# Attention inside a three-stage kernel: the transfers that build the stacked operands are issued by part, not by head

## What was changed

The 12 stacking transfers of a quarter are the same, but their order is by part: first high-high of all four heads, then low-high, then high-low. The queue used to wait for the keys' low part and the queries' low part ahead of the first transfer. Now it waits for the two high parts ahead of the first, for the keys' low part ahead of the fifth, and for the queries' low part ahead of the ninth. The four swaps still stand between the sixth and the seventh. ScalarE's rounding of the keys (`k_hi`) moves from slot 4 to slot 3, which puts it ahead of the exponential of slot 4. On GpSimd the sine product and the sum of the keys move from slot 3 to 2 and the keys' low part from slot 5 to 4.

```diff
+PIECES = [(r, h) for r in range(3) for h in range(4)]
...
-                def stack(q, heads):
-                    if 0 in heads:
-                        sp.wait_ge(k_lo_ready, q + 1)
-                        wait_taken(sp, ("qk", q, 0))
-                        need(sp, score_ready, NB * (q - HC + 1))
-                    for h in heads:
-                        rows = slice(L * h, L * (h + 1))
-                        for r, (k_part, q_part) in enumerate(((K_HI, Q_HI), (K_LO, Q_HI), (K_HI, Q_LO))):
-                            sp.dma_start(stacks[q % HC][L * r:L * (r + 1), :, h, :].bitcast(F32),
-                                         parts[q % 2][rows, k_part:q_part + 1:q_part - k_part, :].bitcast(F32))\
-                                .then_inc(stack_in[q % HC], 16)
+                def stack(q, pieces):
+                    for r, h in pieces:
+                        k_part, q_part = ((K_HI, Q_HI), (K_LO, Q_HI), (K_HI, Q_LO))[r]
+                        if (r, h) == (0, 0):
+                            sp.wait_ge(k_hi_ready, q + 1)
+                            sp.wait_ge(q_hi_ready, q + 1)
+                            need(sp, score_ready, NB * (q - HC + 1))
+                        if (r, h) == (1, 0):
+                            sp.wait_ge(k_lo_ready, q + 1)
+                        if (r, h) == (2, 0):
+                            wait_taken(sp, ("qk", q, 0))
+                        sp.dma_start(stacks[q % HC][L * r:L * (r + 1), :, h, :].bitcast(F32),
+                                     parts[q % 2][L * h:L * (h + 1), k_part:q_part + 1:q_part - k_part, :].bitcast(F32))\
+                            .then_inc(stack_in[q % HC], 16)
...
-                        stack(q + AHEAD, (0, 1))
+                        stack(q + AHEAD, PIECES[:6])
                     if in_quarter(q + AHEAD + 1):
                         swap_pairs(q + AHEAD + 1)
                     if in_quarter(q + AHEAD):
-                        stack(q + AHEAD, (2, 3))
+                        stack(q + AHEAD, PIECES[6:])
...
-                    if s == 4 and in_quarter(q + AHEAD):
+                    if s == 3 and in_quarter(q + AHEAD):
                         k_hi(q + AHEAD)
...
-                        elif s == 3:
+                        elif s == 2:
                             k_sin(q + AHEAD)
                             k_add(q + AHEAD)
-                        elif s == 5:
+                        elif s == 4:
                             k_lo(q + AHEAD)
```

## What the kernel has to compute

```python
x = x + 0.5 * _L0_ffn_ref(_layernorm(x), ...)      # mixture of 64 experts, first pass
x = x + _L0_attn_ref(_layernorm(x), ...)           # the change acts here
x = x + 0.5 * _L0_ffn_ref(_layernorm(x), ...)      # second pass

# in _L0_attn_ref: x is 16 batches x 512 tokens x 256, H = 16 heads, L = 32 latent columns
q_lat = q @ q2l_w.T + q2l_b
k_lat = k @ kv2l_w.T + kv2l_b
v_lat = v @ kv2l_w.T + kv2l_b
q_lat = q_lat * cos + _rotate_half(q_lat) * sin
k_lat = k_lat * cos + _rotate_half(k_lat) * sin
q_for_k = q_lat @ wqk_w.T + wqk_b
att = jnp.einsum('bhql,bhkl->bhqk', q_for_k, k_lat) * L ** (-0.5)
att = softmax(where(causal, att, -inf))
y_lat = jnp.einsum('bhqk,bhkl->bhql', att, v_lat)
```

## Baseline

| | |
|---|---|
| time, median of 3 | 3665.89 us |
| the profiled execution's own time | 3659.52 us |
| its span | 3657.7 us |
| busy: PE / DVE / ACT / POOL | 93% / 48% / 34% / 39% |
| stacking transfers | 768, 128 KB each, median 2.4 us from issue to landing |
| PE busy between 1700 and 1900 us (attention) | 181.48 of 200 us, granted clock 0.95 |

### One profiled run, no edit

One profiled execution on the slowest core, in us unless ns is written; L12 is line 12 of the kernel. 1 busy time (PEld: TensorE's weight loads), 2 busy tenths in 40 slices (PEclk: granted clock), 3 DMA queues, 4 the chain that ended last, 5 costly groups with the idle time before them and its releaser, 6 DMA issues. The chain is left out here.

```text
span 3657.7 us, 58614 instructions
## 1 busy us (share of the span) xinstructions
PE 3410.6 (93%) x21064; PEld 2881.5 (79%) x21064; DVE 1749.3 (48%) x5879; ACT 1241.3 (34%) x2158; POOL 1416.3 (39%) x1459
## 2 busy tenths in 40 slices
PE   7999999999999579899899899969999999999998
PEld 6888889999999446566566666648888889999998
DVE  5555532323332257777767667645555433232332
ACT  3333311111111135555555555543333311111111
POOL 0000025545554356665656556520000045555553
PEclk9999999999999789999999999979999999999999
DMA  3222267888877255555555555542222278888884
GB/s 118 75 77 73 77 213 259 266 261 268 268 254 245 57 126 148 146 139 151 150 136 140 147 135 143 136 131 78 78 77 74 67 274 268 264 265 263 268 268 138
DMA packets 270752, 614.57 MB, mean 168 GB/s; under 512 B 55792, under 2 KB 178736, under 8 KB 253360
## 3 DMA queue, kind: packets, MB, share of 16 engines
q1 hardware_dynamic: 233136, 553.71, 47.1%
q0 software_dynamic: 37376, 57.71, 8.2%
HBM read 404.02 MB, written 71.99 MB: 130 GB/s over the span
## 5 line engine op out<-in xcount | busy, mean ns | idle before, releaser
L548 PE MATMUL d_up<-d_e_xT,d_held_w 128*128 128x160 f32 x6144 | 866.4, 299 | 1.3 <-ACT d_e_xT L675 1.3
L548 PEld LDWEIGHTS d_up<-d_e_xT,d_held_w 128*128 128x128 f32 x6144 | 842.6, 190 | 3.3 <-issue 2.2
L412 POOL TENSOR_TENSOR d_e_unused<-d_e_unused 128x1 f32<-128x1 f32 x192 | 51.0, 266 | 1533.0 <-DVE d_cum_idx L829 986.0
L1595 DVE CUSTOM_DVE_ANT_0 at_ring<-at_ring,at_mask 128x512 f32<-128x512 f32 (+3 forms) x1024 | 491.6, 510 | 286.2 <-PE at_ring L1279 284.9
L880 DVE TENSOR_TENSOR d_e_hT<-d_up,d_e_silu 128x480 f32<-128x480 f32 x256 | 168.3, 657 | 864.8 <-ACT d_e_silu L684 864.8
L558 PE MATMUL d_down<-d_e_hT,d_held_w 128*128 128x160 f32 x3072 | 440.6, 300 | 6.1 <-DVE d_e_hT L880 2.0
L558 PEld LDWEIGHTS d_down<-d_e_hT,d_held_w 128*128 128x128 f32 x3072 | 423.3, 190 | 12.8 <-issue 12.8
L1431 ACT ACTIVATE at_prob<-at_score 128x512 f32<-128x512 f32 (+1 forms) x704 | 374.5, 561 | 132.8 <-PE at_score L1326 128.6
L1279 PE MATMUL at_ring<-at_stacks 96*128 96x512 f32 (+3 forms) x1024 | 324.9, 372 | 98.5 <-DMA at_stacks<-at_parts 73.9
L684 ACT ACTIVATE d_e_silu<-d_up 128x480 f32<-128x480 f32 x256 | 146.0, 570 | 761.4 <-PE d_up L548 761.4
L1279 PEld LDWEIGHTS at_ring<-at_stacks 96*128 96x128 f32 x1024 | 192.5, 206 | 261.8 <-DMA at_stacks<-at_parts 87.6
(11 more groups left out here) (203 smaller groups left out, 5161.3 us busy)
## 6 DMA issues: line engine op xcount, KB each, us to landing
d_held_w<-in_experts SPq DMA_DIRECT2D x128, 2304.0 KB, 9.9
at_stacks<-at_parts SPq DMA_DIRECT2D x768, 128.0 KB, 2.4
xtab<-d_xln SPq DMA_DIRECT2D x32, 512.0 KB, 3.4
at_rot_ks<-at_lat_k SPq DMA_DIRECT2D x128, 128.0 KB, 2.2
at_rot_qs<-at_lat_q SPq DMA_DIRECT2D x128, 128.0 KB, 2.1
d_xin<-in_x SPq DMA_DIRECT2D x16, 512.0 KB, 5.3
d_xres<-in_x SPq DMA_DIRECT2D x16, 512.0 KB, 4.6
x<-d_xout SPq DMA_DIRECT2D x16, 512.0 KB, 3.1
```

What stands on the lines that cost most here:

```text
L548: last = pe.matmul(dst[:, j * CAP:(j + 1) * CAP], e_w1[k][:, c, o:o + P], e_xT[:, c, k, :], start=(c == 0), stop=(c == CC - 1))
L1595: last = dve.tensor_tensor_reduce(w[:, j * width:(j + 1) * width], w[:, j * width:(j + 1) * width], mask[:, BLK - width:BLK], -1.0, 3.0e38 ...
```

## Forecast, written ahead of the run

In attention TensorE was taken as nearly full but losing 62.0 us in 37 waits for stacking, on a loop through SyncE's queue. Taking 37 x 0.73 = 27 us off 3665.9 gave 3639 us, range 3617 to 3663 us.

## Timing with the edit

The kernel now needs 0.71% less time.

The kernel takes 3640.55 us, the median of 5 runs (3631.02 to 3642.75); the kernel before takes 3665.39 us over its 5 runs. The ratio is 0.9929 (95% interval 0.9916 to 0.9942), a saving of 25 us. The profiled execution after is the quickest of the five, 3631.02 us, so the spans of the two profiles lie 28.4 us apart (3657.7 and 3629.3).

What follows compares the result with a forecast made beforehand.

Steps and rivals of the forecast that it cites:

- The loop: Attention: TensorE's first row-maximum matmul waits for stacking; it holds back qk product and transpose, which release shift, then next stacking.
- The sum of the pauses: TensorE's waits for stacking transfers: 37 pauses, 62.0 us in all, each shortened by 0.73 us, giving 27 us.
- swaps, second half and landing: Later stages of a quarter's stacking in SyncE's queue: all were to come 0.73 us earlier.
- The slow clock: TensorE in attention: fewer long pauses may save a little more of slow clock; left out of the sum, no size given.
- The moves on GpSimd: GpSimd's keys' work named one slot earlier: changes nothing, as nothing stands between old and new places in its order.
- The keys' rounding ahead of an exponential: ScalarE: rounding holds slot 4's exponential while awaiting rotated keys, 33 times for 85.4 us before; expected harmless.
- the risk that it would delay the exponentials: ScalarE: delayed exponential holds scores and queries' rounding, 0.5 us in most of 64 quarters; about 3690 us; slower, chance 0.08.
- The order by part: SyncE's stacking: first transfers need only high parts; the queries' low part is asked for at the ninth, long after.

## Looking back

### Why the prediction was right in its total, and where a step was off

The main cause of the saving is the earlier start of the stacking transfers, the ones that lay the parts of keys and queries in `stacks`. SyncE's queue used to wait for VectorE's low part of the queries, which only four of the 12 transfers need: 38.8 us in 53 waits, which are gone after the change. Ahead of them in the queue stand the two transfers of the shift (the row maxima); from one shift to the next is a period, one quarter's turn. Without this wait, stacking starts 1.43 us after the shift's start instead of 2.03 us (means of the first 60 of 63 periods, from the timelines), the mean of all 63 periods falls from 1097.86 / 63 = 17.43 us to 1077.84 / 63 = 17.11 us, and the kernel from 3665.4 to 3640.6 us. With only the waits put back ahead of the first transfer, the rest of the change in place, the kernel took 3670.1 us. So the wait is the cause, and not what came with it.

**The loop.** The prediction said that the queue's work lies on a loop: the last stacking transfer lands, TensorE's first row-maximum matmul goes on, behind it the qk product and the transpose, then the shift, then the next stacking. Right. An unrelated transfer of 0.6 us in the queue ahead of the stacking put the time at 3669.8 us, and the same transfer behind it at 3643.4 us. One place in the queue is on the loop, and the other, behind the last stacking transfer, is free.

**The sum of the pauses.** The prediction took the queue's mean wait, 0.73 us, off each of 37 pauses of TensorE for stacking transfers, 27 us. This term was mis-sized. The pauses fell by 18.8 us (73.9 to 55.1), and part of this is the profile's luck: in the three variants that kept the early start (the keys' rounding back in its old slot, the extra transfer behind the stacking, the order by head) they were 62.0, 62.8 and 64.3 us, 10 to 12 us less than before. One error is that 12 of the 37 pauses were shorter than 0.73 us (0.22 to 0.71 us): with these counted at their own length the sum is 23.6 us. Another is that swaps, second half and landing do not all come 0.73 us earlier: the last stacking transfer of a quarter had been issued 12.85 us after the shift's start before and 12.32 us after the change, 0.53 us earlier. The third is in taking the mean wait of the queue for the quarters in which TensorE pauses (here too, means of the first 60 periods). In every fourth period, which holds 70% of the pauses' time (2.54 of 3.63 us in four periods), stacking started 1.91 us after the shift before and 1.44 us after, 0.47 us earlier, and the pause there fell from 2.54 to 2.10 us, 0.44 us. In the two periods that follow, the queue stood longest (stacking started 2.09 and 2.13 us after the shift), and there TensorE had next to no pause that could shrink, 0.21 and 0.29 us. In the last of the four the pauses were short, and fell from 0.59 to 0.22 us.

**The slow clock.** The prediction said that fewer long pauses may save a little of slow clock, and left that out of its sum; it is the other large part. Between the first and the 64th shift TensorE was busy 8.0 us less in the same 5992 matmuls. Busy time by stretch around the pause before the matmul at 1811.52 us, in the kernel before (the columns as in the other windows: TensorE's busy time is the first after the length, the granted clock the third from the end), shows how a pause costs twice:

```profile
1803.00:1808.00 5.00, 5.00 (x45) 3.26 (x45) 4.07 (x14) 3.82 (x8) 1.75 (x3) 1.00 0.70 199
1808.00:1811.50 3.50, 1.25 (x12) 0.69 (x6) 2.16 (x6) 2.28 (x5) 3.25 (x3) 0.95 0.88 218
1811.50:1813.80 2.30, 2.28 (x3) 0.97 (x4) 0.76 (x2) 0.63 (x1) 2.02 (x3) 0.50 0.41 144
1813.80:1817.00 3.20, 2.96 (x21) 1.85 (x20) 2.48 (x12) 1.56 (x3) 1.10 (x1) 0.88 0.56 169
```

TensorE was busy 1.25 of 3.5 us, and then the granted clock was 0.50, the lower of its two levels (1.2 GHz instead of 2.4), for the 2.3 us in which the row maximum and the qk product run. Both stand on the loop. The two matmuls of the qk product took 1.91 us there. One period earlier, behind a pause of 0.96 us and at a granted clock of 1.00, the same two took 1.02 us (kernel before: start, duration, engine, operation):

```profile
1795.37 1.02 PE L1296 MATMUL at_ring<-at_rot_q,at_qk_w 128*128 128x512 f32 x2
...
1812.12 1.91 PE L1296 MATMUL at_ring<-at_rot_q,at_qk_w 128*128 128x512 f32 x2
```

With an extra 0.6 us transfer in the queue ahead of the stacking, TensorE was busy 9.7 us longer than with it behind, and the kernels differ in nothing but the place of that transfer; so this term comes with the pauses, and the removal of the wait takes part of it away. The Trainium skill, in "TensorE: Matmul & The Clock Gate", Part 1, says that "the default state is throttled, and activity releases the throttle"; the clock of 0.50 behind the pause agrees.

The size of this term differs from profile to profile. Between the first and the 64th shift, TensorE was busy 986.5, 990.2, 992.8 and 996.8 us in the four profiles with the early start (the full change and the three variants that kept it), and 994.6, 1002.6 and 1003.6 us in the three with the late start (the kernel before, the extra transfer ahead, the waits put back). It was not busy for 91.3, 95.9, 95.3 and 98.6 us against 103.3, 113.0 and 107.8 us. In the means that is 8.6 us of slow matmuls and 12.7 us of idle time, close to what the first pair of profiles gives.

Nor does all of the pauses' fall reach the total. Between the first and the 64th shift they fell by 15.0 us (58.2 to 43.2), and all of TensorE's idle time there by 12.0 us; the other 3 us came back as other waits.

So the loop was right, but the total came out as close as it did (3639 us forecast, 3640.6 us measured) by luck: one term was too large and one was missing, and the two errors nearly cancel. In the two profiles, 12 us less of idle time and 8 us less of slow matmuls between the first and the 64th shift, and 3.6 us in the run-in, make 23.6 us of the profiles' difference. The other 4.7 us lie in untouched code, and the medians differ by 25 us.

**The moves on GpSimd.** The prediction said that naming the keys' sine product, sum and low part one slot earlier changes nothing, since GpSimd's order stays. Right: the list of its instructions is the same in both kernels, operation by operation.

**The keys' rounding ahead of an exponential.** The prediction said that this move on ScalarE is harmless. It is not what saves the time, and the risk that it would delay the exponentials enough to make the kernel slower did not come true: TensorE's waits for ScalarE's exponentials between the first and the 64th shift were 18.1 us before and 18.6 us after. With the rounding back in its old slot the kernel took 3644.4 us, ratio 0.9944 (0.9927 to 0.9962) beside 0.9929 (0.9916 to 0.9942) with it moved: no difference shown either way.

**The order by part.** The prediction saw the low part asked for at the ninth transfer, long after it is there. True, but the third transfer is late enough: with the order by head and the three waits each ahead of the first transfer that needs it, the kernel took 3647.5 us, ratio 0.9955 (0.9939 to 0.997). The third transfer's turn comes 1.5 + 1.3 = 2.8 us after the shift's start (the start of the stacking in this variant, 1.47 us, and two issues of 0.65 us, six taking 3.88 us), and the low part is there after 1.96 us in the mean and 2.4 us at most. Whether the order brings the last few us is open.

### What to carry to other kernels

When an in-order queue serves a loop, put each wait in front of the first transfer that needs it, not in front of the group; a wait of 0.6 us a turn was worth 25 us here. To find out whether a queue is on the loop, put a dummy transfer at each of two places: the place where it costs time is on the loop, and the other has slack. When you size such a gain, use the wait as it is in those turns in which the bottleneck engine pauses, and add what TensorE's slow clock behind each pause costs.

### What the runs showed of the hardware

The slow clock was some two fifths of the gain between the first and the 64th shift (8.0 of 20.0 us). Behind the pause of 2.27 us in that kernel the clock was 0.50 at once. Behind the one of 2.65 us in the kernel after (up to 1596.49) it fell later, from 0.80 in the first 1.5 us to 0.53 in the next 3 us (the granted clock is again the third from the end):

```profile
1593.00:1596.50 3.50, 0.85 (x5) 0.49 (x4) 1.75 (x6) 1.49 (x3) 3.19 (x4) 1.00 0.84 207
1596.50:1598.00 1.50, 1.50 (x4) 0.61 (x5) 0.76 (x2) 0.65 (x2) 1.35 (x2) 0.80 0.63 221
1598.00:1601.00 3.00, 3.00 (x16) 2.44 (x18) 2.05 (x11) 1.65 (x4) 1.27 (x1) 0.53 0.59 158
```

One issue of a 128 KB transfer took the queue 0.6 us or a little more, whether its data went to 32 rows of a stack (3.88 us for six; 4.83 us for six in a second half) or came from a table (0.59 us). A further 64 such transfers, 8 MB in all, cost no time that the runs could show where the queue had slack (3643.4 us beside 3640.6 us).
